# The last of 68 gathers of a recommendation tower, done row by row from SyncE's queue

**Trace summary.** How to read it: one execution, slowest core, us unless ns; L and a number is a source line. 1 busy time by engine, 2 the same in 40 slices (tenths; PEclk the granted TensorE clock), 3 DMA queues, 4 the chain that set the end, 5 groups by cost and what they waited for, 6 DMA issues and landing times.

```text
span 113.1 us, 3688 instructions
## 1 busy us (share of the span) xinstructions
PE 103.5 (92%) x1646; PEld 78.5 (69%) x1646; DVE 64.6 (57%) x117; ACT 37.6 (33%) x63; POOL 66.0 (58%) x75
## 2 busy tenths in 40 slices
PE   4998999999999999979999979989999999686992
PEld 4963545454545469958887869888799798575880
DVE  4079999999999999999001703092105520318022
ACT  4011383726262628443202207232541227100320
POOL 2777776777777777778677777777777300000000
PEclk9999999999999999999999999999999999999999
DMA  1799999999998999821123212222221100000000
GB/s 54 233 267 300 249 274 248 260 225 247 213 217 216 236 307 236 264 55 46 52 46 75 51 48 59 61 54 52 55 65 52 48 3 0 6 6 0 0 0 7
DMA packets 5736, 13.81 MB, mean 122 GB/s; under 512 B 1844, under 2 KB 1844, under 8 KB 5720
## 3 DMA queue, kind: packets, MB, share of 16 engines
q1 hardware_dynamic: 3544, 9.11, 31.3%
q0 software_dynamic: 2176, 4.46, 16.3%
HBM read 13.57 MB, written 0.00 MB: 120 GB/s over the span
## 4 chain that ended last, share of the span: by engine, by line
PE 44%; DVE 38%; issue 9%; DMA 4%; ACT 2%; SPq 0%; DVEq 0%
DVE onehot L582 21%; PE layer_ps L324 14%; PE gram L308 12%; DVE rest L592 10%; PE layer_ps L291 8%; PE layer_ps L354 5%; DMA ids_wide<-small_ids 4%; DVE low L595 3%; PE turned L246 2%; PE layer_ps L363 2%; DVE grams L567 2%; DVE cols L450 2%; PE layer_ps L318 2%; ACT pairs L484 1%; ACT ids L490 1%
## 5 line engine op out<-in xcount | busy, mean ns | idle before, releaser
L227 POOL DMA_INDIRECT rows<-table,ids_sb x68 | 65.2, 959 | 21.9 <-issue 20.4
L582 DVE TENSOR_SCALAR onehot<-ids,row_number 125x512 bf16<-125x512 f16 x72 | 23.4, 394 | 4.0 <-ACT ids L490 4.0
L567 DVE STREAM_TRANSPOSE grams<-gram 128x896 f32<-128x896 f32 x4 | 7.3, 1836 | 20.3 <-PE gram L308 20.3
L308 PE MATMUL gram<-cols 128*32 128x28 f32 x1024 | 13.2, 196 | 2.4 <-DVE cols L450 1.1
L308 PEld LDWEIGHTS gram<-cols 128*32 128x32 f32 x1024 | 11.0, 109 | 5.0 <-issue 3.7
L450 ACT COPY cols<-turned 128x512 f32<-128x512 f32 (+1 forms) x14 | 13.1, 950 | 0.6 <-PE turned L246 0.6
L324 PE MATMUL layer_ps<-pairs,w1p 126*128 126x128 f32 x96 | 11.6, 278 | 0.7 <-ACT pairs L484 0.7
L324 PEld LDWEIGHTS layer_ps<-pairs,w1p 126*128 126x128 f32 x96 | 11.0, 192 | 1.2 <-issue 1.2
L274 PE MATMUL gram<-onehot,rest 125*128 125x512 bf16 x48 | 11.3, 379 | 0.4 <-DVE rest L592 0.4
L274 PE MATMUL gram<-onehot,table 125*128 125x512 bf16 x48 | 11.4, 379 | 0.3 <-DMA table<-table 0.3
L592 DVE TENSOR_TENSOR rest<-table 125x1024 f32<-125x1024 f32 x9 | 11.3, 1260 | 0.0
(11 more groups left out here) (47 smaller groups left out, 93.6 us busy)
## 6 DMA issues: line engine op xcount, KB each, us to landing
table<-table SPq DMA_DIRECT2D x9, 448.0 KB
ids_wide<-small_ids SPq DMA_DIRECT2D x9, 256.0 KB, 7.0
rows<-table,ids_sb POOLq DMA_INDIRECT x68, 6.7
w1p<-w_pairs SPq DMA_DIRECT2D x1, 756.0 KB
w1d<-w_dense SPq DMA_DIRECT2D x1, 512.0 KB, 5.7
w2s<-w SPq DMA_DIRECT2D x1, 512.0 KB, 10.7
table<-table SPq DMA_DIRECT2D x9, 52.0 KB
dense_sb<-dense SPq DMA_DIRECT2D x1, 256.0 KB, 7.5
```

The costliest lines, as they stand in the source:

```text
L227: pool.indirect_dma_start(rows[:, t, n, :], None, tables[n], bass.IndirectOffsetOnAxis(ap=ids_sb[:, t, f - 1:f].bitcast(U32), axis=0)).the ...
L308: last = pe.matmul(gram_rows[Q * k:Q * (k + 1), q, 0:G], one, one[:, 0:G], start=True, stop=True)
L567: dve.transpose(by_sample, by_column).then_inc(gram_turned, 1)
L582: dve.tensor_scalar(onehot[:, j % HOTS, c, :], ids16[0:VP, j % 2, :], row_number[:, c:c + 1], None, ALU.is_equal).then_inc(onehot_ready, 1)
```

**Old kernel.**

| | before |
|---|---|
| time, median of 2 runs (lowest to highest) | 115.34 us (115.18 to 115.49) |
| the profiled execution's own time | 114.86 us |
| its span | 113.1 us |
| granted TensorE clock | full throughout |
| PE busy | 103.5 us (92%) |
| DVE busy | 64.6 us (57%) |
| POOL busy | 66.0 us (58%) |
| ACT busy | 37.6 us (33%) |

**Computes.**

```python
e = jnp.stack([tbl_0[ids[:, 0]], ..., tbl_25[ids[:, 25]]], axis=1)
combined = jnp.concatenate([dense_features[:, None, :], e], axis=1)
interactions = jnp.einsum('bfd,bgd->bfg', combined, combined)
iu, ju = jnp.triu_indices(27, k=1)
z = jnp.concatenate([dense_features, interactions[:, iu, ju]], axis=1)
h = jnp.concatenate([z, dense_features], axis=1)        # 512 x 607
h = jnp.maximum(h @ W_top1 + b_top1, 0.0)               # 512
h = jnp.maximum(h @ W_top2 + b_top2, 0.0)               # 256
y = h @ W_top3                                          # 1
```

**Modification.** The last gather of the last tile is taken from GpSimd. For each of its 128 rows SyncE reads the index from SBUF into a register and issues a DMA of the one row of 512 bytes from the table to its partition. Eight rows follow the loads of each of the tables 2 to 8, the other 72 follow the weights. The transpose of the group waits for 128 DMAs instead of one.

```diff
+ROWS_AT_ONCE = 8
...
         @block.sync
         def _(sp):
+            def load_rows(p0, p1):
+
+                for p in range(p0, p1):
+                    row = sp.value_load(ids_sb[p:p + 1, LAST, F - 2:F - 1], min_val=0, max_val=tables[-1].shape[0] - 1)
+                    sp.dma_start(rows[p:p + 1, LAST, len(tables) - 1, :],
+                                 tables[-1][bass.DynSlice(row, 1), :]).then_inc(gathered[LAST][NG - 1], 16)
+
...
                 if j == 1:
                     sp.dma_start(dense_sb[:], dense.rearrange("(p t) d -> p t d", t=TILES)).then_inc(dense_landed, 16)
+                    sp.wait_ge(ids_landed, 16)
+                if j >= 2:
+                    load_rows(ROWS_AT_ONCE * (j - 2), ROWS_AT_ONCE * (j - 1))
             sp.dma_start(w1d[:], w1_dense).then_inc(w1d_landed, 16)
             sp.dma_start(vec[:], vectors).then_inc(vec_landed, 16)
             sp.dma_start(w1p[:], w1_pairs).then_inc(w1p_landed, 16)
             sp.dma_start(w2s[:], w2).then_inc(w2_landed, 16)
+            load_rows(ROWS_AT_ONCE * (RESIDENT - 2), P)
...
             for t in range(TILES):
-                for k in range(NG):
+                for k in range(NG - (t == LAST)):
...
-                pe.wait_ge(gathered[t][k], 16 * len(GROUPS[k]))
+                pe.wait_ge(gathered[t][k], 16 * (P if (t, k) == (LAST, NG - 1) else len(GROUPS[k])))
```

**Predicted.** SyncE's in-order queue was to decide: 17.0 us without rows plus 109 for 128 rows at 0.85 ends at 126; 2.6 to land, 17.4 from last transpose to span end and 2.2 between span and time give 148 us, range 114.5 to 186.

**Effect.** The edit cost 75.4% of the run time.

| | before | after |
|---|---|---|
| time, median | 115.34 us (115.18 to 115.49, 2 runs) | 202.31 us (201.95 to 202.67, 2 runs) |
| ratio to before, 95% interval | | 1.754 (1.744 to 1.764) |
| the profiled execution's own time | 114.86 us | 201.95 us |
| its span | 113.1 us | 200.2 us |
| PE busy | 103.5 us | 114.5 us |

The kernel is 87 us slower.

What follows compares the result with a forecast made beforehand.

Steps and rivals of the forecast that it cites:

- the cost of a row: SyncE's queue: one and a half issues of 0.35 us for index read and address, an estimate; about 0.85 us a row.
- The sum: SyncE's queue in order: 17.0 us without rows, 109 for 128 rows, ending at 126; landing and last stage give 148 us.
- The lookups are late too, but within that sum: Table lookups: eight rows make SyncE's slot 8.1 us against VectorE's 4.99, a delay already inside the queue's time.
- taking the last gather off GpSimd brings the end nothing: GpSimd beside TensorE: frees 0.94 us of an engine with some 4 us to spare, no gain at the end.
- the other side: SyncE's rows: under 0.59 us each, all are in by 95.4 us and time stays 115.3 us; within 2% had 0.25.
- slots fit beside VectorE's work: SyncE's work per table: with a row under 0.59 us it fits beside VectorE's work, so nothing waits.
- The estimate of 161 us: Kernel time if the skill's floor of about 600 ns for a register load holds, a row then costing 0.95 us.
- The upper bound of 186 us: Whole kernel: top of the predicted range, 114.5 to 186 us around 148; slower had chance 0.72.

**Why the prediction was wrong.**

The kernel took 202.3 us. The forecast was that SyncE would need most of the time for the 128 rows, one after the other, and that the kernel would take 148 us, at most 186 us. The direction and this mechanism held, the size did not.

**The main cause.** SyncE's queue worked off one instruction after another and needed 1.25 us for each row whose index it read into a register; 128 rows are 160 us of queue in a kernel of 115 us. With the index read left out and 128 transfers of fixed rows in the same places, the kernel took 115.8 us.

**The step that failed: the cost of a row.** It was put at about 0.85 us: 0.35 us for the issue, which a row of the trace gave, and one and a half times that again for the read and the address, which no row gave (added up exactly this is 0.88 us, and 151 us of time). The runs showed 1.25 us. The issue itself was smaller than assumed, 0.26 us. The rest was 0.99 us: a read of 0.50 us, 0.24 us in four short instructions (by their names in the trace, 0.15 for register arithmetic, 0.02 for an assertion, 0.04 for more arithmetic, 0.03 for a move), and 0.25 us in six gaps between the instructions. The forecast took the read and the address as one lump and sized it by the issue of a transfer; they were five instructions, and the gaps cost about as much as the issue.

**The sum comes out with that term put in.** SyncE's work for one table is called a slot. The sum was 39.2 us (6.16 us to the first slot with rows, 8.9 us for the slots' own loads, 1.9 us for the weight issues, 2.6 us for landing, 17.4 us for the last stage, and 2.2 us between span and time) and 128 times the row. With 1.25 us that is 199 us. Over the 72 rows behind the weights the change itself needed 1.27 us a row (from 90.47 to 181.7 us), which gives 201 us. The remaining differences are small and go both ways: the last row landed 1.2 us after its issue began, not 2.6, and the queue still waited 2.0 us for its buffers, for which the sum had no term.

**"The lookups are late too, but within that sum"** held, and the runs show both halves of it. With only the 56 rows between the table loads left to SyncE and the other 72 given back to GpSimd, nothing waited for a row and the kernel still took 152.5 us, 37 us over before, since a slot with its eight rows lasted 11.5 us where VectorE had needed 4.99 us to work one table. With all 128 rows behind the weight loads the lookups were on time and the kernel took 220.8 us.

**That taking the last gather off GpSimd brings the end nothing** held. With one plain transfer of 128 fixed rows in its place the kernel took 115.7 us, ratio 1.004 (1.001 to 1.007). In before the last gather, issued at 87.7 us and landing 2.5 to 3.3 us later, was there at least 4.7 us ahead of its transpose at 95.7 us, so nothing waited for it.

**That a row under 0.59 us would leave the time as it was** was the other side. It agrees with the run without the index read, where a row cost 0.29 us and the time was 115.8 us. The bound itself was worked out from the last row alone, and its words "slots fit beside VectorE's work" do not come out of the same numbers: eight rows at 0.59 us and 1.27 us of loads are 6.0 us, more than the 4.99 us of a round. By them slots fit only under 0.47 us a row, an estimate; nothing between 0.29 and 1.25 us was run, so neither bound is tested.

**The page on the read.** The Trainium skill ("DMA: Bandwidth & Descriptors", Latency and other measured facts) states a floor of about 600 ns for a tensor load. The 128 reads here took 0.44 to 0.68 us, with a median of 0.50 us, so the typical read is somewhat cheaper than that floor, and here the measurement decides. The estimate of 161 us made with it was low all the same, since the arithmetic and the gaps behind the read, 0.49 us a row, were not in it.

**The range.** Only the read and the address had no row, and they were multiplied by 128: each 0.1 us there is 12.8 us of time. The upper bound of 186 us allowed a row 1.15 us; the case of 1.25 us was not thought of, since the parts of a read and an address were not counted out.

**What to carry to other kernels.**

When a step is repeated a hundred times in one queue, count its instructions before pricing it, the gaps among them, and keep the range as wide as the one term without a measurement, times its count. Reading an index into a register cost the queue more than issuing the transfer that it addresses (here 0.50 us against 0.26), so a row at a time is for a handful of rows; one indirect DMA did 128 rows in 0.94 us of GpSimd. And before work is moved off an engine, look whether anything waits for that engine: here nothing did, so even a move at the price of one transfer's issue, 0.54 us, was worth nothing.

**What the runs showed of the hardware.**

- A wait of TensorE of 47 us for the last row hardly lengthened the stage behind it. From the last transpose of the gathered rows to the end of the span it took 17.5 us after the change and 17.4 us before. It took 17.2 us in the run without the index read and 17.8 us in that with one plain transfer, both at full clock, so a difference of 0.1 us is not resolved. The granted clock had fallen to half during the wait. The stretches behind it show how it came back (us, busy of PE, PEld, DVE, ACT and POOL, granted clock, DMA share, GB/s):

```profile
182.60:186.00 3.40, 2.80 (x133) 2.27 (x133) 0.00 (x0) 0.37 (x1) 0.00 (x0) 0.50 0.02 5
186.00:190.00 4.00, 4.00 (x150) 3.51 (x148) 1.62 (x2) 0.00 (x0) 0.00 (x0) 0.96 0.01 4
```

  The clock was 0.50 (1.2 GHz) in the first 3.4 us of work and 0.96 in the next 4.0 us. The first 128 products ran in that slow stretch and took 1.93 us, against 1.28 us before (the first line is from before, the second from after):

```profile
97.06 1.28 PE L308 MATMUL gram<-cols 128*32 128x28 f32 x128 [1.09 <-DVE cols L450]
183.67 1.93 PE L320 MATMUL gram<-cols 128*32 128x28 f32 x128 [0.51 <-issue]
```

  In before TensorE had waited 1.09 us ahead of these products for VectorE's copy of the four transposes ahead of the last; after the change this copy was long done, and the wait was 0.51 us: the products started 0.98 us behind the start of the last transpose, against 1.36 us before. So the shorter wait gave back 0.38 us of the 0.65 us that these products took longer. With all 128 rows behind the weight loads TensorE waited 104.5 us, and the stage took 17.7 us.
- 128 transfers of one fixed row of 512 bytes each on SyncE's queue, at 0.29 us from issue to issue, cost the kernel nothing clear of noise: 115.82 us against 115.46, ratio 1.002 (0.998 to 1.006).
